# Four graph layers on one core: pairs read across two PSUM banks, layer 0's logits split over two engines, new orders and banks

**Trace summary.** How to read it: one execution, slowest core, us unless ns; L and a number is a source line. 1 busy time by engine, 2 the same in 40 slices (tenths; PEclk the granted TensorE clock), 3 DMA queues, 4 the chain that set the end, 5 groups by cost and what they waited for, 6 DMA issues and landing times.

```text
span 249.1 us, 5801 instructions
## 1 busy us (share of the span) xinstructions
PE 226.5 (91%) x1767; PEld 206.0 (83%) x1767; DVE 229.6 (92%) x813; ACT 192.7 (77%) x599; POOL 168.4 (68%) x247
## 2 busy tenths in 40 slices
PE   7688999999999999998999999999999999898760
PEld 7577789897788999988997899989989988787750
DVE  0798889999998999999999999999999999999992
ACT  2756683688997969899768969985886798977583
POOL 3004314985748777786979968773695967789992
PEclk9999999999999999999999999999999999999995
DMA  7975621321721222112414132210000020000115
GB/s 196 310 193 126 168 44 45 86 87 25 112 77 45 45 84 87 42 45 43 128 45 84 42 87 86 47 42 3 1 0 3 0 84 5 22 23 0 42 45 175
DMA packets 12145, 17.58 MB, mean 71 GB/s; under 512 B 1104, under 2 KB 5968, under 8 KB 12112
## 3 DMA queue, kind: packets, MB, share of 16 engines
q1 hardware_dynamic: 9520, 12.85, 16.1%
q0 software_dynamic: 2304, 4.20, 10.2%
q10 hardware_dynamic: 288, 0.14, 0.2%
HBM read 17.17 MB, written 4.19 MB: 86 GB/s over the span
## 4 chain that ended last, share of the span: by engine, by line
PE 43%; DVE 35%; ACT 9%; DMA 5%; issue 4%; SPq 1%; POOL 1%; DVEq 0%; ACTq 0%
PE banks L1155 21%; DVE wgt_all L838 6%; PE banks L1095 6%; DVE fstats L889 6%; PE banks L1122 4%; DVE fres_all L881 4%; DVE fres_all L869 4%; DVE wgt_all L846 4%; DVE banks L803 4%; PE banks L1112 3%; DMA w<-in_L_gnn_weight 3%; PE banks L1080 3%; PE banks L1132 3%; PE banks L1152 2%; DMA mask_all<-adj_turned 2%
## 5 line engine op out<-in xcount | busy, mean ns | idle before, releaser
L535 POOL TENSOR_TENSOR frstd<-fvar,minus_half 128x4 f32<-128x4 f32 x64 | 65.2, 1022 | 22.5 <-DVE fvar L895 9.1
L1155 PE MATMUL banks<-vals_all,wgt_all 128*128 128x129 f32 x512 | 63.3, 277 | 2.5 <-DVE wgt_all L838 1.3
L1155 PEld LDWEIGHTS banks<-vals_all,wgt_all 128*128 128x128 f32 x512 | 59.5, 191 | 4.3 <-DVE wgt_all L838 1.8
L838 DVE SCALAR_TENSOR_TENSOR wgt_all<-banks,gain,mask_all 128x256 f32<-128x256 f32 x128 | 52.5, 472 | 0.9 <-PE banks L1112 0.9
L530 POOL TENSOR_TENSOR xb_all<-xs_all,bias_cen 128x256 f32<-128x256 f32 x58 | 41.8, 741 | 11.6 <-ACT xs_all L668 6.6
L889 DVE BATCH_NORM_STATS2 fstats<-fres_all 128x6 f32<-128x256 f32 x128 | 47.5, 415 | 0.1
L668 ACT ACTIVATE xs_all<-fres_all,frstd 128x128 f32<-128x128 f32 x112 | 36.0, 411 | 3.7 <-POOL frstd L535 3.7
L1155 PE MATMUL banks<-xs_all,wgt_all 128*128 128x128 f32 x256 | 31.7, 277 | 2.5 <-DVE wgt_all L846 2.5
L1155 PEld LDWEIGHTS banks<-xs_all,wgt_all 128*128 128x128 f32 x256 | 29.8, 192 | 3.5 <-DVE wgt_all L846 3.4
L1122 PE MATMUL banks<-fxT,fxTa 128*128 128x256 f32 x128 | 30.8, 384 | 0.2 <-DVE fres_all L881 0.2
L1122 PEld LDWEIGHTS banks<-fxT,fxTa 128*128 128x128 f32 x128 | 22.9, 190 | 3.7 <-DVE fres_all L881 0.4
(11 more groups left out here) (93 smaller groups left out, 427.8 us busy)
## 6 DMA issues: line engine op xcount, KB each, us to landing
xT_all<-x_turned SPq DMA_DIRECT2D x16, 256.0 KB, 3.2
mask_all<-adj_turned POOLq DMA_DIRECT2D x16, 256.0 KB, 3.8
x_all<-x_laid SPq DMA_DIRECT2D x16, 256.0 KB, 2.7
out<-xs_all SPq DMA_DIRECT2D x16, 256.0 KB, 2.2
bias<-biases_laid SPq DMA_DIRECT2D x1, 128.0 KB, 8.2
w_pack<-W_and_columns ACTq DMA_DIRECT2D x1, 68.0 KB, 3.3
w_fast<-W_turned ACTq DMA_DIRECT2D x1, 64.0 KB, 3.6
w_nat<-in_L_gnn_W SPq DMA_DIRECT2D x1, 64.0 KB, 4.9
```

What stands on the lines that cost most here:

```text
L535: nc.gpsimd.tensor_tensor(frstd[:, int(l), slot(n), :], fvar[:, int(l), slot(n), :], minus_half[:, :, :], ALU.pow).then_inc(fast_pool[k], 1)
L838: last = nc.vector.scalar_tensor_tensor(out=wgt(u)[:, c, :], in0=place(f"rows{l}", u), scalar=gain[:, u, c, 1:2], in1=maskT(u)[:, c, :], o ...
L1155: last = nc.tensor.matmul(place(f"out{l}", u)[:, b * width:(b + 1) * width], wgt(u)[:, c, b * P:(b + 1) * P], (vals if l in "01" else xs)( ...
```

**Old kernel.**

- median of 3 runs: 251.91 us (251.71 to 251.98)
- the profiled execution's own time: 251.35 us
- its span: 249.1 us
- TensorE (PE) matmuls busy: 226.5 us, 91%
- VectorE (DVE) busy: 229.6 us, 92%
- ScalarE (ACT) busy: 192.7 us, 77%
- GpSimd (POOL) busy: 168.4 us, 68%
- mean granted TensorE clock: 0.989 of full speed

**Reference program.**

```python
x = layernorm(x + gat0(x, adj))       # h = x W^T; softmax over edges of leaky_relu(s_src + s_dst); alpha @ h
x = layernorm(x + gat1(x, adj))       # the same with other weights
x = layernorm(x + local(x, adj))      # sigmoid(leaky((x*a_r) x^T)) where adj == r+1, times x, + bias
x = layernorm(x + relational(x, adj)) # sum over r of (adj == r+1) x W_r, + bias
```

**Change tried.** Where a pair's two banks are neighbours in ascending order, one operation reads the logits, or the row sums, of both graphs; elsewhere there are still two. VectorE keeps layer 0's logits for 6 pairs, and ScalarE has them for the other 10; the gains and the transposes of the logits wait for whichever engine did it. The banks and all five orders are new. By the new lists the operations are:

| | before | after |
|---|---|---|
| VectorE, logits of layer 0 | 32 | 9 |
| ScalarE, logits of layer 0 | 0 | 12 |
| VectorE, logits of layer 1 | 32 | 20 |
| VectorE, row sums of layer 0 | 32 | 22 |
| VectorE, row sums of layer 1 | 32 | 18 |
| pairs with norm1 on VectorE, ScalarE, GpSimd | 1, 9, 6 | 0, 4, 12 |
| pairs with norm2 on VectorE, ScalarE | 2, 14 | 1, 15 |
| pairs with the variance steps on VectorE (all layers) | 24 | 26 |

The idle products that TensorE ran near the end (`warm:4`, `warm:5`) are gone, and the masks may be loaded six pairs ahead of their use (AHEAD) instead of three. The diff, with the lists of ORDER left out:

```diff
-AHEAD = 3
+AHEAD = 6
...
 BANKS = {
     "turn": "5",
-    "h0": "01 23 67 56 01 71 01 53 72 26 16 27 64 16 10 56",
-    "rows0": "4 4 3 5 5 1 6 0 6 0 0 4 7 7 7 0",
-    "out0": "45 23 67 74 73 10 61 21 21 46 50 71 07 64 34 54",
-    "xT1": "4 4 7 4 7 4 6 0 1 3 3 7 7 6 2 4",
-    "h1": "32 40 17 42 72 50 43 72 31 42 32 05 52 67 21 43",
-    "rows1": "0 1 6 3 1 4 7 5 7 1 1 2 4 3 5 0",
-    "out1": "32 65 16 42 51 54 31 50 15 27 10 52 14 60 21 34",
-    "xT2": "7 2 4 4 6 5 5 2 3 3 3 1 3 7 5 6",
-    "score": "60 53 46 06 60 05 46 65 31 34 56 37 57 61 45 16",
-    "out2": "6 5 1 0 7 5 3 6 1 1 5 3 7 1 4 1",
-    "agg": "0 5 6 4 0 6 4 4 4 7 3 2 4 6 1 4",
-    "out3": "5 7 0 4 7 7 4 7 4 6 2 2 4 4 6 6",
+    "h0": "01 23 47 45 56 30 27 67 34 25 56 13 01 34 01 23",
+    "rows0": "4 6 3 3 6 7 5 0 0 7 0 4 6 5 4 0",
+    "out0": "01 20 13 45 34 34 67 67 40 50 56 12 34 75 47 23",
+    "xT1": "7 3 1 6 4 4 1 0 1 2 3 6 7 2 7 7",
+    "h1": "72 23 01 56 12 12 12 67 13 37 62 01 67 23 56 12",
+    "rows1": "6 4 7 0 5 5 5 0 2 4 7 0 1 7 7 3",
+    "out1": "67 01 01 67 34 12 67 56 04 75 67 01 45 56 56 01",
+    "xT2": "3 0 4 1 3 4 7 2 0 7 1 6 2 4 1 0",
+    "score": "56 50 34 50 34 46 72 25 24 34 23 01 43 56 23 01",
+    "out2": "5 0 7 0 4 4 2 5 2 3 0 1 4 5 2 0",
+    "agg": "5 5 0 6 4 4 5 5 0 4 2 2 5 0 3 0",
+    "out3": "2 4 0 6 7 4 5 7 5 0 0 3 5 5 3 5",
 }
...
@@ -302,6 +302,11 @@
         def place(phase, u):
             bank_used = banks[:, bank_of(phase, u), :]
             return bank_used[:, u % H * (512 // H):(u % H + 1) * (512 // H)] if PHASES[phase] == 1 else bank_used
+
+        def both(phase, n):
+
+            lower, upper = (bank_of(phase, u) for u in graphs(n))
+            return banks[:, lower:upper + 1, :] if upper == lower + 1 else None
 
         ps_adjT = banks[:, 0, 0:NB * N // 2].bitcast(BF16).rearrange("p (b n) -> p b n", b=NB)
         ps_xT = banks[:, 1, :]
@@ -604,8 +610,18 @@
                 for u in graphs(n):
                     nc.scalar.copy(fxT(u)[:, :], place(f"xT{l}", u)).then_inc(fast_act[k], 1)
 
+            def logits(l, n, k):
+                act.wait_ge(fast_pe[k], at("pe", "h0", final(n)))
+                pair_view = both("h0", n)
+                pieces = [(slot(n), pair_view)] if pair_view is not None else [(slice(u, u + 1), banks[:, bank_of("h0", u):bank_of("h0", u) + 1, :]) for u in graphs(n)]
+                for us, view in pieces:
+                    parts = view[:, :, 0:NB * HC].rearrange("p u (b c) -> p u b c", b=NB)[:, :, :, D:HC]
+                    last = nc.scalar.copy(logit[:, 0, us, :, :], parts)
+                last.then_inc(fast_act[k], 1)
+
             def gains(l, n, k):
-                act.wait_ge(fast_dve[k], at("dve", f"logits{l}", n * H))
+                copier = doer(f"logits{l}", n)
+                act.wait_ge(signals[copier][k], at(copier, f"logits{l}", n * H))
                 nc.scalar.activation(gain[:, slot(n), :, :], logit[:, int(l), slot(n), :, :], ACT.Exp, scale=SLOPE - 1).then_inc(fast_act[k], 1)
 
             def exponentials(l, n, k):
@@ -673,7 +689,7 @@
                 factor, floor = VARIANCE[l]
                 nc.scalar.activation(fvar[:, int(l), slot(n), :], fstats[:, slot(n), :, 2], ACT.Copy, bias=floor, scale=factor).then_inc(fast_act[k], 1)
 
-            steps = {"seen": note_odd, "var": variances, "xT": copy_xT, "gains": gains, "v": exponentials, "vals": values, "xTa": copy_xTa, "sigmoid": sigmoids,
+            steps = {"seen": note_odd, "var": variances, "xT": copy_xT, "logits": logits, "gains": gains, "v": exponentials, "vals": values, "xTa": copy_xTa, "sigmoid": sigmoids,
                      "high": high_part, "agg": copy_gathered, "norm": normalize}
             for step, l, n in order("act"):
                 steps[step](l, n, n % K)
@@ -806,13 +822,15 @@
                 dve.wait_ge(fast_pe[k], at("pe", f"h{l}", final(n)))
                 if l == "1":
                     dve.wait_ge(fast_pool[k], at("pool", "pow0", n * H))
-                for u in graphs(n):
-                    parts = place(f"h{l}", u)[:, 0:NB * HC].rearrange("p (b c) -> p b c", b=NB)[:, :, D:HC]
+                pair_view = both(f"h{l}", n)
+                pieces = [(slot(n), pair_view)] if pair_view is not None else [(slice(u, u + 1), banks[:, bank_of(f"h{l}", u):bank_of(f"h{l}", u) + 1, :]) for u in graphs(n)]
+                for us, view in pieces:
+                    parts = view[:, :, 0:NB * HC].rearrange("p u (b c) -> p u b c", b=NB)[:, :, :, D:HC]
                     if l == "0":
-                        done_now = nc.vector.tensor_copy(logit[:, 0, u, :, :], parts)
+                        done_now = nc.vector.tensor_copy(logit[:, 0, us, :, :], parts)
                     else:
-                        done_now = nc.vector.tensor_tensor(logit[:, 1, u, :, :], parts,
-                                                           frstd[:, 0, u, :].rearrange("p (b a) -> p b a", a=1).to_broadcast([P, NB, 2]), ALU.mult)
+                        done_now = nc.vector.tensor_tensor(logit[:, 1, us, :, :], parts,
+                                                           frstd[:, 0, us, :].rearrange("p u (b a) -> p u b a", a=1).to_broadcast([P, us.stop - us.start, NB, 2]), ALU.mult)
                 done_now.then_inc(fast_dve[k], 1)
 
             def peak(l, n, k):
@@ -847,12 +865,14 @@
 
             def row_sums(l, n, k):
                 dve.wait_ge(fast_pe[k], at("pe", f"out{l}", final(n)))
-                for u in graphs(n):
-                    sums = place(f"out{l}", u)[:, 0:NB * (D + 1)].rearrange("p (b c) -> p b c", b=NB)[:, :, D]
+                pair_view = both(f"out{l}", n)
+                pieces = [(slot(n), pair_view)] if pair_view is not None else [(slice(u, u + 1), banks[:, bank_of(f"out{l}", u):bank_of(f"out{l}", u) + 1, :]) for u in graphs(n)]
+                for us, view in pieces:
+                    sums = view[:, :, 0:NB * (D + 1)].rearrange("p u (b c) -> p u b c", b=NB)[:, :, :, D]
                     if l == "0":
-                        last = nc.vector.tensor_scalar(frow[:, u, :], sums, TINY, None, ALU.max)
+                        last = nc.vector.tensor_scalar(frow[:, us, :], sums, TINY, None, ALU.max)
                     else:
-                        last = nc.vector.scalar_tensor_tensor(out=fsum[:, u, :], in0=sums, scalar=TINY, in1=frstd[:, 0, u, :],
+                        last = nc.vector.scalar_tensor_tensor(out=fsum[:, us, :], in0=sums, scalar=TINY, in1=frstd[:, 0, us, :],
                                                               op0=ALU.max, op1=ALU.mult)
                 last.then_inc(fast_dve[k], 1)
 
@@ -1097,7 +1117,8 @@
                     last.then_inc(fast_pe[k], 1)
 
             def gather_d(l, n, k):
-                pe.wait_ge(fast_dve[k], at("dve", f"logits{l}", n * H))
+                copier = doer(f"logits{l}", n)
+                pe.wait_ge(signals[copier][k], at(copier, f"logits{l}", n * H))
                 nc.tensor.transpose(place(f"h{l}", n * H)[0:H * NB, 260:260 + P], logit[:, int(l), slot(n), :, 1].rearrange("p u b -> p (u b)"), ident[:, :]).then_inc(fast_pe[k], 1)
 
             def spread_top(l, n, k):
```

More of the change, by code:

```diff
@@ L572, in _ @@
             steps = {"mask": cast_mask, "bias": biases, "pow": powers, "low": low_part, "var": variances, "fscale": scales, "xTa": scale_xTa, "norm": normalize}
-            for step, l, n in order("pool")[1:]:
-                steps[step](l, n, n % K)
+            for step, l, n in order("pool"):
+                if (step, n) != ("mask", 0):
+                    steps[step](l, n, n % K)
             pool.wait_ge(redo_set, 1)
```

**Effect.** The edit saved 2.6% of the run time.

The changed kernel took 245.87 us (median of 4 runs, 245.06 to 246.51) beside 251.81 us for the kernel before: ratio 0.9744, 95% interval 0.9703 to 0.9785. In a later set of runs it took 245.38 us beside 252.63 us: ratio 0.9694, interval 0.9634 to 0.9754. The profiled execution took 246.51 us, its span is 244.7 us.

A forecast was written before the change was run, and what follows sets the result against it. VectorE's list was taken to set the time: reads (3.5 + 1.8 + 3.6 us) and norm1 (2.2 us) take about 11 us off it, some two thirds, about 7.5 us, reaching the end: 244.3 us, range 239.5 to 249.0.

The forecast's parts named there:

- VectorE is the full engine, and TensorE has room: Mid-span: VectorE busy 39.49 and 39.43 us of 40; TensorE, at 301 and 331 matmuls, could hold a higher pace.
- The size of the reads: On VectorE: logits reads save 3.5 us in layer 0 and 1.8 us in layer 1, row sums 3.6 us.
- two thirds reach the end: Whole kernel: of about 11 us taken off VectorE, some two thirds, about 7.5 us, shorten the time.
- The new orders as a risk: Neighbouring banks and new orders lengthen TensorE's bank waits or delay row spreads; 14 us of waits gives 255 us; slower: 0.09.
- norm1's size: One pair's norm1 leaves VectorE: four operations of 0.556 us, 2.2 us.
- norm2's: One pair's norm2 leaves VectorE: 4 x 0.332 = 1.3 us, set against added small operations and longer merged reads.

**Why the prediction held in size and failed in its reason.**

The prediction said that VectorE's list sets the time, that the change takes 11 us of reads and norms off it, that two thirds of that reach the end, and so 244.3 us, within 239.5 to 249.0 (251.9 less 7.5 is 244.4, a tenth more). The measured 245.87 us (251.81 us for the kernel before) lies in that range and the way was right. That the number held was luck: of the 8.9 us of reads that it counted on, two thirds would be 5.9 us, and they gave at most some 2.3 us; the orders that it named as a risk gave 5.0 us.

The main cause of the gain is the new orders and banks, with the norms, mask loads and idle products as they go with them, and not the shortened reads. With these alone, every read on VectorE and none merged, the kernel took 247.68 us beside 252.63 us for the kernel before and 245.38 us for the whole change: 5.0 of 7.2 us (by the 95% interval of its ratio, 0.9752 to 0.9867, 3.4 to 6.3 us). In that kernel VectorE's idle time between 20 and 200 us was 2.2 us, against 6.4 us before, and TensorE did 1426 matmuls there instead of 1381. That trace is of its fastest execution, 245.89 us.

**That VectorE is the full engine, and TensorE has room,** held: VectorE was busy 39.5 us and more of 40 in the middle of the changed kernel too, and TensorE's count over the first 200 us rose from 1486 to 1533 matmuls. That each microsecond off VectorE's load shortens the time did not follow from it, as the steps below show.

**The size of the reads** was wrong by half. The prediction took 59 reads off at 0.15 us each, 8.9 us; the trace shows 4.5 us (13.8 us busy before, 9.3 us after). The timeline of VectorE shows the reason, first for the changed kernel and then for a pair of single reads in the kernel before (start us, length us):

```profile
100.86 0.15 DVE L915 SCALAR_TENSOR_TENSOR fvar<-fstats,fvar 128x4 f32<-128x4 f32 x1
100.93 0.15 DVE L842 TENSOR_REDUCE minus_dmax<-banks 128x1 f32<-128x4 f32 x1
101.00 0.68 DVE L889 SCALAR_TENSOR_TENSOR fres_all<-banks,xb_all 128x512 f32<-128x512 f32 x1
```

```profile
152.50 0.23 DVE L812 COPY logit<-banks 128x4 f32<-128x4 f32 x2
```

Each small operation lasts 0.15 us, but the next one starts 0.07 us after its start, and two reads together cover 0.23 us: the list is charged about 0.07 us for a read, and 59 x 0.07 = 4.1 us, close to the 4.5 us. The profile before showed it ahead of the change: 32 reads of 153 ns had 3.5 us of busy time, not 4.9. The Trainium skill says in "Perfetto Trace Analysis", section "Optimizing Scalar/DVE Operations", that the profiled latency of an instruction is about twice the engine-busy time of its data access, because the half that acknowledges the write overlaps with the next instruction. The trace agrees in the ratio, with 0.15 and 0.07 us.

**That two thirds reach the end** was wrong for the merged reads. With the merging alone undone in the changed kernel, VectorE was busy 2.0 to 2.6 us longer (226.1 us against 224.1 and 223.4 us) and the time was 245.85 us beside 252.54 us (ratio 0.9723, 0.9688 to 0.9757), where the whole change took 245.87 and 245.38 us in other sets (ratios 0.9744 and 0.9694). With the logits of layer 0 put back on VectorE too early, undoing the merging as well took the time from 250.05 to 251.09 us, with overlapping intervals. With all 64 pairs of reads merged in the old orders (the second graph's values left out), 2.3 us of busy time went from the stretch between 20 and 200 us, the matmuls in it stayed at 1379 against 1381, and the kernel gained 0.34% (ratio 0.9966, 0.9932 to 0.9999). VectorE's idle time there rose from 6.4 to 8.6 us: the time freed inside the fixed list turned into waiting.

**The new orders as a risk** was the step that failed outright. The prediction named them only as the way to lose, by longer waits for banks. They were what gained: VectorE's waits became shorter, and norms moved off it. The prediction had these norms, and norm1's size was about right (2.0 us gone, 2.2 us predicted); norm2's was half (0.7 us gone from the group of norm2 and norm3, 1.3 us predicted). How sharply places count was seen when layer 0's logits were put back on VectorE some steps too early: it waited 9.4 us for the projections (1.7 and 2.7 us in two executions of the changed kernel), and the kernel took 250.05 us.

What stays open: how the 2.3 us between the orders alone and the whole change divide. The merging has at most about 1 us by the comparisons above, none of them clear of noise, which leaves ScalarE's share of the logits; the runs that differ in it alone were not made side by side, so that is argued and not shown. In the two profiled executions, of nearly the same time (245.89 and 245.65 us), TensorE had done 1538 and 1536 matmuls at 200 us, so they show no gain of the reads. Orders, banks, the split of the norms, the masks loaded further ahead and the idle products left out weren't tried apart from each other. With the orders alone VectorE was busy 227.0 us instead of 229.6 us, so the moved norms may have a part of the 5.0 us by the prediction's own reason.

**What to carry to other kernels.**

Price a small operation by the start of the next one behind it, not by its length: here that was half. On a full engine with a fixed list, ask of saved time where the list waits next, and look for gains in the places of steps: the new orders and banks, with what goes with them, gave 5 us here, the merging of 39 pairs of reads at most about 1 us, not clear of noise. And when a step is moved back for an experiment, put it where its input is ready, and read the waits before the time.

**What the runs showed of the hardware.**

A merged read of eight columns from two banks lasted 155 ns against 148 ns for four columns of one bank, so the second bank and its four columns added 7 ns.

In the profiled execution of the changed kernel TensorE's granted clock fell early on. The windows (PE first, the clock behind the five engines):

```profile
8.00:12.00 4.00, 2.43 (x19) 1.79 (x18) 3.96 (x17) 0.74 (x5) 0.48 (x1) 0.98 1.11 228
12.00:16.00 4.00, 2.64 (x12) 2.67 (x13) 2.50 (x14) 1.64 (x7) 0.06 (x1) 0.50 1.09 354
16.00:20.00 4.00, 4.00 (x25) 3.71 (x24) 1.08 (x8) 2.79 (x9) 0.00 (x0) 0.67 0.20 40
```

After a stretch with 19 matmuls, 2.43 us busy of 4, the clock was 0.50 (1.2 of 2.4 GHz), and 16 matmuls of the next group took 3.60 us where a like group at full clock took 1.95 us. Why it fell in this execution is not settled: in a later execution of the same kernel the clock stayed at 1.00 in these windows, and so it did with the orders alone, after as little work:

```profile
8.00:12.00 4.00, 2.33 (x19) 1.69 (x17) 3.96 (x17) 0.41 (x2) 0.48 (x1) 1.00 1.10 229
12.00:16.00 4.00, 2.91 (x25) 2.76 (x25) 2.80 (x17) 3.69 (x12) 0.05 (x1) 1.00 1.08 357
```

The Trainium skill, "TensorE: Matmul & The Clock Gate", section "Part 1: The HAM clock gate", says that the gate gives either half or full rate by how busy the engine has been; the trace agrees with 0.50 for the lower level. The three executions of this kernel with a mean clock under 0.97 took 246.5 us, the other seven 243.3 to 245.7 us.
